# A second accumulator and a second chain of waits for the scatter-adds of a mixture of experts

## The chip, the cores and the metric

The kernel runs on one core of one Trainium2 chip. The metric is the device time of one execution in microseconds (us), the median of several runs; lower is better. A profiled execution, taken separately, gives the trace from which all durations here are read.

## What is computed

One transformer layer on 2 x 1024 rows of width 512, in float32. After a modulated layer norm comes causal attention with 16 heads, and then a mixture of 64 experts. The second half is the one that matters here:

```
scores = softmax(x @ gate_w.T)
topk_w, topk_idx = top_k(scores, 6)
# each expert takes at most 128 rows
g = silu(buf @ w_gate)          # [64, 128, 352]
u = buf @ w_up
d = (g * u) @ w_down            # [64, 128, 512]
y = sum over the 6 choices of topk_w * d
y = y + silu(h @ sh_gate.T) * (h @ sh_up.T) @ sh_down.T
x = x + gb * y
```

Each expert's weights are three matrices of 512 x 352 floats. Each of its up to 128 result rows of 512 floats has to be added to one of the 2048 rows of the output.

## The kernel before

The program is a sequence of blocks, and in each block every engine has an instruction stream of its own, ordered by semaphores alone.

The first block makes the modulation and the first layer norm. The second is attention: for each of 4 groups of heads and 2 batches, TensorE projects q, k and v, and forms scores and their products. Q and k are split in two parts, which SP's queue lays out for the next group by DMA (`lay_parts`, L548). Ahead of its loop over the groups, SP fills `slot_dram`, the table that says which row sits in which slot of which expert, with the number of an unused row (L582). The fill counts on `init_out`, on which SP waits at the block's end (L586).

The third block makes the output projection, the second norm, the shared expert, the routing and the scatter of row numbers into `slot_dram`. It writes the base of the result (the residual and the shared expert's part) into `out`, and the normed rows into `h2_dram`. In its end the first expert's weights are loaded and the rows of the first four experts are gathered.

The last block is the expert loop, over experts e = 0 to 63, unrolled by 4 (u = e mod 4).

- SP loads the weights of expert e into one of four buffers, in three DMAs (`load_expert`, L938, L939, L941), as soon as the down product of expert e - 4 is done.
- TensorE in step e forms the gate half of expert e (L1432), turns the hidden values of e - 1 (L1445) and the gathered rows of e + 1 (L1425), forms the up half of e, and the down product of e - 1 (L1458).
- ScalarE applies Silu to the gate half (L1504) and rounds the split parts; VectorE forms the lower parts, and weighs the result of expert e - 2 into `dsc[u]` (L1539, L1548), which raises `d_out`.
- POOL in step e gathers the rows of expert e + 4 from `h2_dram` by an indirect DMA (`gather`, L961), copies the row numbers of e into `add_idx[u]` (L1402), waits for `d_out`, waits until the scatter-add of expert e - 1 has landed (`added`), and issues the scatter-add of e: an indirect DMA which adds 128 rows of 2 KB to rows of `out` (L1408). Rows of two experts can be the same row of `out`, so two scatter-adds into one array must not be under way together.

POOL's DMAs, gathers and scatter-adds alike, go through one software queue (q0 in the profile); SP's go through a hardware queue (q1).

Of the kernel before, what the change touches and what calls it, by code (L numbers as in the profile page):

```python
# [22 lines left out]
P = 128  # L23
F32 = mybir.dt.float32
# [4 lines left out]
ALU = mybir.AluOpType  # L29
AX_X = mybir.AxisListType.X  # L30

B, S, D = 2, 1024, 512
T = B * S
KD = D // P
NT = T // P
# [8 lines left out]
E, F, TOPK, CAP = 64, 352, 6, 128  # L44
# [13 lines left out]
UNROLL = 4  # L58
# [26 lines left out]
def build(nc, x, wqkv, bqkv, wo, bo, gatew, wgu, wd, shgu, shd, c, wmod, out):  # L85
# [3 lines left out]
    h2_dram = nc.dram_tensor("h2_dram", [TD, D], F32, kind="Internal").ap()  # L89
    oT_dram = nc.dram_tensor("oT_dram", [D, T], F32, kind="Internal").ap()  # L90
    slot_dram = nc.dram_tensor("slot_dram", [CAP * E, 2], F32, kind="Internal").ap()
    h2_rows = h2_dram.rearrange("(t p) d -> p t d", p=P)
    oT_cols = oT_dram.rearrange("(k p) t -> p k t", p=P)

    with ExitStack() as ctx:
        def sb(name, shape, dt=F32, scope=ctx):
            return scope.enter_context(nc.sbuf_tensor(name, shape, dt))

        def sem(name):
            return ctx.enter_context(nc.semaphore(name))  # L100

        def wait_alone(eng, what, value):

            eng.wait_ge(what, value)
            eng.nop(nofuse=True)  # L105
# [9 lines left out]
        zeros = sb("zeros", [P, D])  # L115
# [54 lines left out]
        init_out = sem("init_out")  # L170
# [12 lines left out]
        with nc.Block() as block:  # L183
            @block.sync
            def _(sp):
                sp.dma_start(cT, c).then_inc(c_in, 16)

                def load_mod(n):
                    if n >= WM_BUFS:
                        sp.wait_ge(mod_mm, n - WM_BUFS + 1)  # L190
                    sp.dma_start(wm[n % WM_BUFS], wmod[MODS[n]]).then_inc(wm_in[n % WM_BUFS], 16)

                for b in range(B):
                    sp.dma_start(xs[:, b * TB:(b + 1) * TB, :], x_rows[:, b * TB:(b + 1) * TB, :])\
                        .then_inc(x_in[b], 16)
                    load_mod(2 * b)
                    load_mod(2 * b + 1)
                sp.dma_start(bq[:, :, :], bqkv).then_inc(small_in, 16)
                sp.dma_start(boT[:, :], bo).then_inc(small_in, 16)
                load_mod(4)  # L200
                load_mod(5)
                sp.dma_start(wg[:, :, :], wqkv[0].rearrange("p (a c) -> p a c", c=P)).then_inc(wg_in, 16)

                n_rows = 0
                for r, m in enumerate(ROWS):
                    sp.wait_ge(mod_out, MODS.index(m) + 1)
                    sp.wait_ge(mod_fix, FIXES[m])
                    for b in range(B):
                        for part in range(B):
                            sp.dma_start(rowsB[part * HALF:(part + 1) * HALF, r, b, :],  # L210
                                         mod_row[b * HALF:(b + 1) * HALF, m, :]).then_inc(rows_out, 16)
                            n_rows += 1
                sp.wait_ge(small_in, 32)
                sp.wait_ge(rows_out, 16 * n_rows)
# [264 lines left out]
        def pairs(step):  # L479


            def run(eng):
                with eng.Fori(0, NG - 1) as g:
                    for b in range(B):
                        step(g, b, False)
                for b in range(B):
                    step(NG - 1, b, b == B - 1)
            return run

        def successor(g, b):  # L490
            return (g, 1) if b == 0 else (g + 1, 0)
# [56 lines left out]
        def lay_parts(eng, done, splits, b, laid, heads=range(HG)):  # L548

            for part, buf, which in ((0, qs[b], (0, 0, 1, 1)), (1, ks[b], (0, 1, 0, 1))):  # L550
                eng.wait_ge(done, splits + 2 * (part + 1))
                for h in heads:
                    for row, lo in enumerate(which):
                        src = (part_lo if lo else part_hi)[part]
                        eng.dma_start(buf[row * HD:(row + 1) * HD, h, :].bitcast(F32),
                                      src[h * HD:(h + 1) * HD, :]).then_inc(laid, 16)

        with nc.Block() as block:
            @block.sync
            def _(sp):  # L560
                def load_w(g):
                    sp.dma_start(wg[:, :, :], wqkv[g].rearrange("p (a c) -> p a c", c=P)).then_inc(wg_in, 16)

                def step(g, b, last):
                    it = g * B + b
                    if not last:
                        lay_parts(sp, split_next[1], it * SPLITS, successor(g, b)[1],
                                  parts_in[successor(g, b)[1]])
                    if b == 0 and not isinstance(g, int):

                        sp.wait_ge(p_ready, (it + 1) * NP + 6)
                        load_w(g + 1)
                    sp.wait_ge(o_done, START + it * TB + TB)
                    sp.dma_start(oT_cols[:, g, b * S:(b + 1) * S] if isinstance(g, int) else
                                 oT_cols[:, bass.ds(g, 1), b * S:(b + 1) * S].rearrange("p a t -> p (a t)"),
                                 oS[:, b, :]).then_inc(o_stored[b], 16)

                for b in range(B):
                    sp.sem_inc(o_stored[b], DSTART)
                lay_parts(sp, split_first[1], 0, 0, parts_first[0], SP_HEADS)  # L580

                sp.dma_start(slot_dram.rearrange("(p e) w -> p e w", e=E), empty[:, :, :]).then_inc(init_out, 16)  # L582
                pairs(step)(sp)
                for b in range(B):
                    sp.wait_ge(o_stored[b], DSTART + 16 * NG)
                sp.wait_ge(init_out, 16)  # L586

            @block.gpsimd
            def _(pool):
# [357 lines left out]
        def exists(e):  # L947

            return not isinstance(e, int) or 0 <= e < E

        def gather(pool, e, i, u):

            if not exists(e):
                return
            if not isinstance(i, int) or i > 0:
                wait_alone(pool, xe_in[u], i * 16)
            nc.gpsimd.tensor_copy(get_idx[u][:, :], slot_tok[:, bass.ds(e, 1)]).then_inc(get_ready, 1)  # L957
            pool.wait_ge(get_ready, e + 1)  # L958
            if not isinstance(i, int) or i > 0:
                wait_alone(pool, xt_mm, e - UNROLL + 1)  # L960
            pool.indirect_dma_start(  # L961
                out=xe[u], out_offset=None, in_=h2_dram,
                in_offset=bass.IndirectOffsetOnAxis(ap=get_idx[u][:, 0:1], axis=0),
                bounds_check=TD - 1, oob_is_err=True).then_inc(xe_in[u], 16)
# [384 lines left out]
        add_idx = [sb(f"add_idx{u}", [P, 1], U32) for u in range(UNROLL)]  # L1349
# [13 lines left out]
        d_mm = sem("d_mm")  # L1363
        d_read = sem("d_read")
        d_out = sem("d_out")
        added = sem("added")

        FULL_AND_REST = ((P, slice(0, FC - 1)), (FR, slice(FC - 1, FC)))

# [3 lines left out]
        def over_experts(eng, step):  # L1373


            for u in range(UNROLL):
                step(0, u)
            with eng.Fori(1, E // UNROLL - 1) as i:  # L1378
                for u in range(UNROLL):
                    step(i, u)  # L1380
            for u in range(UNROLL):
                step(E // UNROLL - 1, u)

        with nc.Block() as block:
# [11 lines left out]
            @block.gpsimd  # L1396
            def _(pool):
                def step(i, u):
                    e = i * UNROLL + u
                    gather(pool, e + UNROLL, i + 1, u)  # L1400

                    nc.gpsimd.tensor_copy(add_idx[u][:, :], slot_tok[:, bass.ds(e, 1)]).then_inc(add_ready, 1)  # L1402
                    pool.wait_ge(add_ready, e + 1)
                    wait_alone(pool, d_out, e + 1)
                    if exists(e - 1):
                        wait_alone(pool, added, e * 16)

                    pool.indirect_dma_start(  # L1408
                        out=out, out_offset=bass.IndirectOffsetOnAxis(ap=add_idx[u][:, 0:1], axis=0),
                        in_=dsc[u], in_offset=None, compute_op=ALU.add,  # L1410
                        bounds_check=T - 1, oob_is_err=False).then_inc(added, 16)

                over_experts(pool, step)
                pool.wait_ge(added, E * 16)

            @block.tensor
            def _(pe):
# [208 lines left out]
```

## Time and profile before

| what | us |
|---|---|
| median of 3 timed runs | 1538.3 |
| lowest and highest of them | 1533.35, 1543.51 |
| the profiled execution, from its first to its last instruction | 1532.7 |

The profiled execution has only its span on record, not a time taken like those of the timed runs; the span is 5.6 us under their median. The page of the profile cuts the span into 40 equal slices of 38.3 us; busy shares are in tenths. The DMA share is the mean over the core's sixteen DMA engines. It adds up packets' own durations, so it can exceed 1 where packets of two queues wait for each other on an engine.

### The profile page before, as it was taken

Reading aid. Unit: us, or ns where it says so; the run is one execution under the profiler, and the core shown is the slowest. Engines: PE = TensorE matmul, PEld = TensorE weight load, DVE = VectorE, ACT = ScalarE, POOL = GpSimd, SP = SyncE. Lnnn points to the kernel's source line nnn. Section 1 sums busy time; section 2 is a strip of 40 time slices with the busy share of each in tenths; the row PEclk is TensorE's granted clock in tenths of the full one; section 3 lists DMA queues with packets and bytes.
Section 4 is the critical chain, followed back from the end, with each engine's and each line's share of the span. In section 5 each row is a group of like instructions: output and inputs, shape, how many; then the busy total and the mean of one; then the engine's idle time right before and its main releaser. Section 6 shows DMA issues by size and latency. Waiting matters only on the chain. (4 is left out here: it accounts for less than half of the span.)

```text
span 1532.7 us, 25547 instructions
## 1 busy us (share of the span) xinstructions
PE 1373.7 (90%) x8388; PEld 894.0 (58%) x8388; DVE 838.4 (55%) x1628; ACT 584.9 (38%) x1229; POOL 392.9 (26%) x428
## 2 busy tenths in 40 slices
PE   5779989998999998569999999899889998989985
PEld 3346555665656566248474754566666666666653
DVE  4337555564656577454645552455555555555544
ACT  2246556564656666222121300333333333333321
POOL 0110101001010100014142425144443444344432
PEclk9989999999999999769999999899999999999998
DMA  7443414041432400810100021899999999999983
GB/s 302 100 107 78 101 41 111 36 111 44 104 77 62 112 16 15 308 56 29 55 28 28 28 85 29 318 333 308 312 310 306 324 299 322 296 328 307 321 276 71
DMA packets 79743, 248.96 MB, mean 162 GB/s; under 512 B 13600, under 2 KB 13984, under 8 KB 70304
## 3 DMA queue, kind: packets, MB, share of 16 engines
q1 hardware_dynamic: 61776, 212.77, 42.6%
q0 software_dynamic: 17872, 34.96, 10.3%
q8 instruction: 55, 0.90, 0.3%
q14 instruction: 40, 0.33, 0.1%
HBM read 182.79 MB, written 29.79 MB: 139 GB/s over the span
## 5 line engine op out<-in xcount | busy, mean ns | idle before, releaser
L753 DVE TENSOR_REDUCE arena<-psum 128x1 f32<-128x128 f32 (+7 forms) x256 | 192.1, 754 | 150.8 <-PE psum L641 148.3
L1432 PE MATMUL psum<-arena 128*128 128x352 f32 x768 | 244.7, 461 | 0.0
L714 ACT ACTIVATE arena<-psum,arena 128x128 f32<-128x128 f32 (+7 forms) x256 | 189.8, 742 | 115.0 <-DVE arena L753 111.4
L624 PE MATMUL psum<-hT,wg 128*128 128x512 f32 x384 | 186.9, 615 | 9.6 <-PEq L183 7.7
L1432 PEld LDWEIGHTS psum<-arena 128*128 128x128 f32 x768 | 142.7, 191 | 66.3 <-issue 1.3
L1016 POOL DMA_INDIRECT slot_dram<-entry,dest_u x96 | 96.6, 1006 | 319.2 <-DVE tok_id L1314 291.2
L1408 POOL DMA_INDIRECT out<-arena,add_idx x64 | 104.8, 1638 | 277.1 <-DMA out<-arena,add_idx 229.2
L651 PE MATMUL psum<-ident,arena 128*128 128x128 f32 x1152 | 173.2, 276 | 2.4 <-ACT arena L531 1.9
L639 PE MATMUL psum<-ks,qs 128*128 128x512 f32 (+3 forms) x384 | 151.3, 453 | 16.5 <-issue 6.8
L1504 ACT ACTIVATE arena<-psum 128x352 f32<-128x352 f32 x64 | 29.6, 463 | 308.9 <-PE psum L1432 308.9
L1528 DVE TENSOR_TENSOR guT_lo<-psum,guT_hi 128x256 fp32r<-128x256 f32 (+1 forms) x128 | 39.6, 351 | 189.8 <-ACT guT_hi L1497 189.8
L531 ACT COPY arena<-psum 128x512 f32<-128x512 f32 (+2 forms) x192 | 101.7, 530 | 82.2 <-PE psum L651 81.3
L651 PEld LDWEIGHTS psum<-ident,arena 128*128 128x128 f32 x1152 | 123.4, 141 | 9.3 <-issue 3.1
L539 POOL CAST arena<-arena 128x512 fp32r<-128x512 f32 x28 | 17.1, 610 | 391.1 <-ACT arena L505 322.9
L624 PEld LDWEIGHTS psum<-hT,wg 128*128 128x128 f32 x384 | 68.5, 196 | 66.3 <-issue 62.5
L639 PEld LDWEIGHTS psum<-ks,qs 128*128 128x128 f32 x384 | 64.5, 192 | 62.2 <-issue 46.4
L531 DVE COPY arena<-psum 128x128 f32<-128x128 f32 (+3 forms) x192 | 92.5, 482 | 12.2 <-PE psum L651 12.2
L664 PE MATMUL psum<-arena 128*32 128x128 f32 x2304 | 94.4, 279 | 3.7 <-DVE arena L763 3.0
L1458 PE MATMUL psum<-wd_hi,guT_hi 128*128 128x512 f32 (+1 forms) x192 | 93.0, 485 | 1.3 <-DVE guT_lo L1528 1.3
L1425 PE MATMUL psum<-ident,late_a 128*128 128x128 f32 x256 | 42.4, 289 | 53.2 <-DMA late_a<-h_dram,get_idx 46.3
L1062 PE MATMUL psum<-arena 128*128 128x512 f32 x192 | 88.8, 608 | 1.4 <-DVE arena L1174 1.4
L1539 DVE SCALAR_TENSOR_TENSOR arena<-psum,arena,rowsB 128x512 f32<-128x512 f32 x128 | 89.4, 738 | 0.4 <-PE psum L1458 0.4
(164 smaller groups left out, 2237.8 us busy)
## 6 DMA issues: line engine op xcount, KB each, us to landing
arena<-wgu SPq DMA_DIRECT2D x48, 1408.0 KB, 7.0
arena<-wd SPq DMA_DIRECT2D x48, 512.0 KB, 7.6
late_b<-wgu SPq DMA_DIRECT2D x16, 1408.0 KB, 7.1
qs<-arena SPq DMA_DIRECT2D x124, 128.0 KB, 2.4
ks<-arena SPq DMA_DIRECT2D x124, 128.0 KB, 2.4
arena<-wd SPq DMA_DIRECT2D x48, 192.0 KB, 9.5
late_b<-wd SPq DMA_DIRECT2D x16, 512.0 KB, 7.6
arena<-wmod SPq DMA_DIRECT2D x6, 1024.0 KB, 12.8
```

Of the source, the lines that this page charges most:

```text
L531: ins = nc.scalar.copy(dst, src) if mine == 0 else nc.vector.tensor_copy(dst, src)
L624: last = nc.tensor.matmul(psum[:, p_bank(r, p), :], wg[:, k * 3 + part, :], hT[:, k, b * S + n * GN:b * S + (n + 1) * GN], start=(k == 0), ...
L639: nc.tensor.matmul(s[:, a:e], qs[b][:, h, i * P:(i + 1) * P], ks[b][:, h, a:e], start=True, stop=(e < w))
L651: last = nc.tensor.transpose(psum[:, BANKS[m % 2], (j - j0) * P:(j - j0 + 1) * P], prob[:, n % 4, j * P:(j + 1) * P], ident[:, :])
L664: last = nc.tensor.matmul(psum[h * HD:(h + 1) * HD, O_BANK, 0:P], v[b][:, j, h * HD:(h + 1) * HD], pT[:, i % 2, h, j * P:(j + 1) * P], sta ...
L714: nc.scalar.activation(prob[:, n % 4, 0:w], s_bank(n)[:, 0:w], ACT.Exp, bias=low[:, i % 2, h:h + 1], scale=-1.0, accum_out=den[:, i % 2, h ...
L753: nc.vector.tensor_reduce(low[:, i % 2, h:h + 1], s_bank(n)[:, 0:(i + 1) * P], AX_X, ALU.min)\
L1016: pool.indirect_dma_start(out=slot_dram, out_offset=bass.IndirectOffsetOnAxis(ap=dest_u[:, t, k:k + 1], axis=0), in_=entry[:, t, k, :], in ...
L1408: pool.indirect_dma_start(out=out, out_offset=bass.IndirectOffsetOnAxis(ap=add_idx[u][:, 0:1], axis=0), in_=dsc[u], in_offset=None, comput ...
L1432: last = nc.tensor.matmul(psum[:, 2 + up, 0:F], xeT[u % 2][:, k, :], wgu_s[u][:, k, up * F:(up + 1) * F], start=(k == 0), stop=(k == KD - 1))
L1458: last = nc.tensor.matmul(psum[:, 4 + u % 2, :], guT_parts[u % 2][x][0:w, k, :], wd_parts[u % 2][y][0:w, k, :], start=(k == 0 and (x, y) = ...
L1539: i_ = nc.vector.scalar_tensor_tensor(out=part_sum[b], in0=psum[:, 4 + u % 2, :], scalar=w_row[:, b, bass.ds(e, 1)], in1=rowsB[:, 2, b, :] ...
```

## The change

A second array of 2048 x 512 floats, `odd_dram`, is set to zero by sixteen stores of 256 KB on SP's queue, ahead of SP's loop in the attention block. In the expert loop the experts of even number add into `out` as before, those of odd number into `odd_dram`. Each of the two has its own semaphore, so a scatter-add waits for the scatter-add two experts back instead of the one before it. After the loop POOL waits for both chains, and one DMA on its queue adds `odd_dram` to `out`, from DRAM to DRAM, viewed as 512 rows of 8 KB.

```
+    odd_dram = nc.dram_tensor("odd_dram", [T, D], F32, kind="Internal").ap()
+    odd_rows = odd_dram.rearrange("(t p) d -> p t d", p=P)
...
                 sp.dma_start(slot_dram.rearrange("(p e) w -> p e w", e=E), empty[:, :, :]).then_inc(init_out, 16)
+                for t in range(NT):
+                    sp.dma_start(odd_rows[:, t, :], zeros[:, :]).then_inc(init_out, 16)
                 pairs(step)(sp)
...
-                sp.wait_ge(init_out, 16)
+                sp.wait_ge(init_out, 16 * (1 + NT))
...
-        added = sem("added")
+        added = [sem("added_even"), sem("added_odd")]
+        sums = (out, odd_dram)
+        merged = sem("merged")
...
                     wait_alone(pool, d_out, e + 1)
-                    if exists(e - 1):
-                        wait_alone(pool, added, e * 16)
+                    if exists(e - 2):
+                        wait_alone(pool, added[u % 2], (i * (UNROLL // 2) + u // 2) * 16)

                     pool.indirect_dma_start(
-                        out=out, out_offset=bass.IndirectOffsetOnAxis(ap=add_idx[u][:, 0:1], axis=0),
+                        out=sums[u % 2], out_offset=bass.IndirectOffsetOnAxis(ap=add_idx[u][:, 0:1], axis=0),
                         in_=dsc[u], in_offset=None, compute_op=ALU.add,
-                        bounds_check=T - 1, oob_is_err=False).then_inc(added, 16)
+                        bounds_check=T - 1, oob_is_err=False).then_inc(added[u % 2], 16)

                 over_experts(pool, step)
-                pool.wait_ge(added, E * 16)
+                for chain in added:
+                    wait_alone(pool, chain, E // 2 * 16)
+                pool.dma_start(out.rearrange("(r c) d -> r (c d)", c=4), odd_dram.rearrange("(r c) d -> r (c d)", c=4),
+                               accum_op=ALU.add, max_dma_last_dim=4 * D).then_inc(merged, 16)
+                pool.wait_ge(merged, 16)
```

## Rows read from the trace of the kernel before

**Rows 1.** The page's 40 slices: DMA share in tenths, and GB/s.

```profile
DMA  7443414041432400810100021899999999999983
GB/s 302 100 107 78 101 41 111 36 111 44 104 77 62 112 16 15 308 56 29 55 28 28 28 85 29 318 333 308 312 310 306 324 299 322 296 328 307 321 276 71
```

**Rows 2.** The chain of waits in time: start us, us, what; first and last of 54.

```profile
1006.59 7.83 DMA out<-arena,add_idx
1014.51 0.54 issue
...
1462.11 7.28 DMA out<-arena,add_idx
```

**Rows 3.** Waits, 1000 to 1460 us: who, for whom: us in total, times, longest.

```profile
POOL out L1408 <- DMA out<-arena,add_idx: 206.3, 52, 5.4
...
PE psum L1425 <- DMA late_a<-h_dram,get_idx: 40.6, 44, 2.2
```

**Rows 4.** POOL's timeline, 1204 to 1214 us: start, duration, instruction [idle before, releaser].

```profile
1204.70 1.61 POOL L1408 DMA_INDIRECT out<-arena,add_idx  x1 [3.40 <-DMA out<-arena,add_idx]
...
1207.41 1.28 POOL L961 DMA_INDIRECT late_a<-h_dram,get_idx  x1 [0.90 <-POOL get_idx L957]
1208.69 0.66 POOL L1402 COPY add_idx<-slot_tok 128x1 uint32 x1
1213.07 1.61 POOL L1408 DMA_INDIRECT out<-arena,add_idx  x1 [3.71 <-DMA out<-arena,add_idx]
```

**Rows 5.** The chain of waits near the loop's end: down products of two experts.

```profile
1488.73 2.13 PE psum L1458 x9
...
1496.36 2.08 PE psum L1458 x9
```

**Rows 6.** DMA queues, 1100 to 1400 us: packets, MB, share of 16 engines.

```profile
DMA packets 26057, 93.32 MB, mean 311 GB/s; under 512 B 2763, under 2 KB 2763, under 8 KB 21594
...
q1 hardware_dynamic: 18358, 75.31, 71.8%
q0 software_dynamic: 7699, 18.01, 26.3%
```

**Rows 7.** SP's timeline: the last part of the weight loads of experts 5 and 7.

```profile
989.31 0.34 SPq L941 DMA_DIRECT2D arena<-wd  x1
...
1004.48 0.34 SPq L941 DMA_DIRECT2D arena<-wd  x1
```

**Rows 8.** DMA issues, that part for experts 5, 6, 7: us to landing.

```profile
arena<-wd SPq DMA_DIRECT2D x1, 192.0 KB, 9.4
...
arena<-wd SPq DMA_DIRECT2D x1, 192.0 KB, 10.7
...
arena<-wd SPq DMA_DIRECT2D x1, 192.0 KB, 11.5
```

**Rows 9.** Windows: length, engines' busy time, then PEclk, DMA share, GB/s.

```profile
966.00:986.00 20.00, 20.00 (x76) 13.44 (x75) 7.31 (x13) 8.14 (x16) 0.40 (x2) 0.90 1.02 382
990.00:1016.00 26.00, 24.10 (x104) 17.02 (x103) 15.25 (x27) 9.47 (x21) 9.25 (x11) 1.00 1.02 333
1526.80:1529.20 2.40, 0.00 (x0) 0.00 (x0) 0.00 (x0) 0.00 (x0) 0.00 (x0) 0.50 0.84 109
...
958.00:963.00 5.00, 0.00 (x0) 0.00 (x0) 0.00 (x0) 0.00 (x0) 0.00 (x0) 0.67 0.57 211
```

**Rows 10.** Line 1504 from 1000 us on: count, duration ns, first and last start.

```profile
L1504 ACT ACTIVATE arena<-psum x59: 463/463/465, 1005.6 to 1508.4; 128x352 f32<-128x352 f32 x59
```

**Rows 11.** Timeline, 1517 to 1526 us: the last result and the last scatter-add.

```profile
1518.61 0.69 DVE L1548 TENSOR_TENSOR arena<-arena 128x512 f32<-128x512 f32 x1
...
1524.72 1.57 POOL L1408 DMA_INDIRECT out<-arena,add_idx  x1 [3.77 <-DMA out<-arena,add_idx]
```

**Rows 12.** SP's timeline in the attention block, 83 to 104 us.

```profile
83.27 0.58 SPq L582 DMA_DIRECT2D slot_dram<-empty  x1
103.09 1.14 SPq L555 DMA_DIRECT2D qs<-arena  x2
```

## The prediction

> **What bounds the kernel now.** I read the page's slices first [rows 1]. From slice 25 on, some 990 us to the end, the expert loop runs: there the DMA line stands at 9 and the GB/s line near 310. The page alone thus names a full resource. The chain of waits, read next, names another: from 1006.59 us to 1462.11 us it is one scatter-add after another, 53 repeats of "DMA out<-arena,add_idx, about 7.8 us" and 0.8 us of issue [rows 2]. (1462.11 - 1006.59) / 53 = 8.60 us per expert. The list of waits of that stretch says who is held: the scatter's issue on POOL waits 206 us for the scatter before it, and TensorE waits 41 us for gathered rows [rows 3]. POOL's timeline links the two: scatter at 1204.70, index copy, gather at 1207.41, then nothing until the scatter has landed and the next one starts at 1213.07 [rows 4]. A gather stands behind the scatter that POOL holds, so a late scatter is a late gather and a late transpose on TensorE. The bound is the chain scatter, landing, scatter.
>
> Is anything close behind it? I asked two things.
>
> TensorE: near the end, when few weights are left to load, the down products of two successive experts start at 1488.73 and 1496.36, 7.63 us apart, with no wait between them [rows 5]. That is its floor.
>
> DMA: from 1100 to 1400 us the two queues' packets fill 71.8% + 26.3% = 98.1% of the sixteen engines, and move 93.32 MB [rows 6]. 300 / 8.60 = 34.9 experts, so 2.67 MB each, of which 2.16 MB are weights (3 x 512 x 352 floats). The packets of one expert thus take 0.981 x 8.60 = 8.43 us. Some of that is time in which packets of two queues stand in each other's way, so it is an upper price. That the engines are really near their limit shows just as the loop starts. Weight loads are then still issued at TensorE's pace, the last part of each at 989.31, 996.90 (a row left out) and 1004.48, 7.6 us apart, but take 9.4, 10.7 and 11.5 us to land [rows 7, 8]. They land (1004.48 + 11.5 - 989.31 - 9.4) / 2 = 8.6 us apart: at 7.6 us per expert DMA falls behind by up to 1 us each time.
>
> So the chain is the bound by only a little, and what comes next is DMA, not TensorE.
>
> **The change, part by part.**
>
> Two chains. A scatter now waits for the scatter two experts back. That one has two periods, over 16 us, to land, where a landing takes some 7.8 us [rows 2]: the wait of 206 us goes [rows 3]. POOL's own work in a step runs from 1204.70 to the end of the index copy, near 1209.4, under 5 us of 8.6 [rows 4], so POOL does not become the bound. What stays on POOL is the wait for the expert's result; behind it is queued the gather for the expert five ahead, and TensorE waits for that.
>
> What is late next is the weights. Price per expert, c, from both sides. Lower: weights almost alone, from 966 to 986 us, move at 382 GB/s, so 2.16 MB take 5.66 us [rows 9]; scatter and gather add 0.263 x 8.60 = 2.26 us [rows 6]; 7.92 us together. Upper: 8.43 us from above, or the landing spacing of 8.6 us. Between lies the stretch with the same mixture and a backlog, 990 to 1016 us: 333 GB/s [rows 9], which makes 2.67 / 0.333 = 8.03 us. I take c = 8.2 us, between 8.03 and 8.43, the two rows with the same mixture.
>
> The loop: the activation that closes the first half of each expert's product has 59 records from 1005.6 (expert 5) to 1508.4 (expert 63) [rows 10]: 58 periods in 502.8 us, 8.67 each, two hitches included. At c = 8.2 they are 58 x (8.67 - 8.2) = 27 us shorter. Besides, expert 5's weights landed at 989.31 + 9.4 = 998.7 [rows 7, 8] and were first used near 1003, half a matmul series before 1005.6; these 4 us of lead are used up too. Together 31 us, and in general 58 x (8.67 - c) + 4.
>
> The tail: the last result is ready at 1518.61 + 0.69 = 1519.3, but its scatter starts at 1524.72, behind the one before it [rows 11]. In the new order it waits only for expert 61's, and can start near 1520: 4.8 us less.
>
> The merge: 4.19 MB are added from DRAM to DRAM after both chains have landed, and nothing covers it. No row shows such a transfer. A plain store of 1 MB to DRAM keeps the engines 0.57 x 5 = 2.85 us busy, so 4 MB take 11.4 us. A scatter-add of 256 KB with no other traffic keeps them 0.84 x 2.4 = 2.02 us [rows 9]; sixteen of those make 32.3 us. An adding transfer reads its target as well, so I take two plain passes, 22.8 us, which lies between. Its rows are 8 KB where the scatter's are 2 KB, and the scatter's short burst has a slow start, both reasons to stay below 32. Start and landing: the last scatter-add starts at 1524.72 [rows 11] and its data moves from 1526.8 to 1529.2 [rows 9], so 2.1 us ahead, and I allow 0.6 us for its landing. Merge: 25.5 us, ends 14 and 35.
>
> The Trainium skill ("DMA: Bandwidth & Descriptors", section "Anatomy of one DMA — SWDGE (gpsimd) path") fits a transfer issued by GpSimd as 2.0 us plus its bytes over 436 GB/s, by estimate 11.6 us for 4.19 MB; the sum would then be 1514 us. The rows speak against it here: a scatter-add of the same bytes cost 2.8 times the engine time of a plain store.
>
> The zeros: sixteen stores of 256 KB on SP's queue. SP issues the slot table's fill at 83.27 and then nothing until 103.09 [rows 12]. Sixteen issues at the 0.58 us of that row are 9.3 us and end near 93; the data, 11.4 us by the store's price, lands by 98. The q and k parts issued from 103.09 follow behind it, so nothing waits: 0 us. If that gap were not there, it would cost up to 11 us. The final wait on SP has hundreds of us to spare, and the index arithmetic of the two counters is a few register operations in POOL's idle time: 0.
>
> Sum: -31 - 4.8 + 25.5 = -10.3 us. The profiled execution's span is 1532.7, 5.6 us below the median of 1538.3; I carry that difference unchanged: 1538.3 - 10.3 = 1528 us.
>
> **The rivals.**
>
> TensorE becomes the bound. If DMA loses less between queues once it is never idle, the period falls to 7.63 us: 58 x (8.67 - 7.63) = 60 us less, -60 - 4.8 + 25.5 = -39: 1499 us. For it: the sum of the parts, 7.92, is not far off. Against it: the landing times that grow at 7.6 us [rows 8].
>
> DMA is already full, so c = 8.6, the landing spacing itself. Place: the weight queue. Price: the loop gains only 58 x 0.07 + 4 = 8 us, the tail 4.8, and the merge takes 25.5: +13, 1551 us, slower. The point from which it decides is where 58 x (8.67 - c) + 4 + 4.8 equals 25.5, c = 8.38. For it: shares of 98 to 102% [rows 6, 9]. Against it: 333 GB/s in one stretch, where the loop's mean is 311.
>
> [...]
>
> The change doesn't do what it says: the scatters still follow one another, since both chains leave through POOL's one software queue, and a gather queued behind two scatters lands as late as now. Then only the merge and the tail count: -4.8 + 25.5, 1559 us. Against it: the wait is on the issue, not in the queue, and with no other traffic the data of a scatter takes 2.4 us [rows 9], far less than the 7.8 to its landing.
>
> **How the numbers follow.** One per cent, 15 us, is about what a measurement of this kernel tells from no change. The forecast, c from 8.0 to 8.43, gives 1518 to 1541 and gets 0.55; TensorE's floor 0.21; full DMA 0.15; no overlap 0.09. Below 1523 lie all of the second and the part of the first with c under 8.12, some 0.17: faster 0.38. Above 1554 lie the last case and the third with a dear merge (35 us, 1560), and a little of the first: slower 0.17. The rest, 0.45, is within 1%. The range runs from TensorE's floor to the full DMA with a merge somewhat dearer than taken: 1498 to 1556. The forecast's own is 1510 to 1548.
>
> **What would show it.** Right: in the loop POOL's scatter waits for the vector engine's result, not for a scatter; scatter issues lie about 8.2 us apart; TensorE or the scalar engine now waits for weight loads, which land over 12 us after issue; the chain of waits runs through weight loads; and one transfer from odd_dram of about 23 to 26 us stands alone at the end. Wrong: a TensorE without waits at 7.6 us (the first rival); a period still at 8.6 us with weights late (the second) or with the scatter wait still there (the third); a merge outside 14 to 35 us; attention that ends later than before, which would mean that the zeros are not covered.

## The result and the profile after

| | before | after |
|---|---|---|
| median of 20 runs each, us | 1536.0 | 1531.8 |
| lowest and highest, us | 1531.7, 1549.5 | 1522.9, 1537.3 |
| profiled execution, span, us | 1532.7 | 1529.6 |

The ratio after to before is 0.996, with a 95% interval of 0.9942 to 0.9978: 3 to 9 us faster, under 1%. Ratios lie near the quotients of the means and not of the medians, because executions of one kernel fall into two groups: of the 20 of before, 14 took 1531.7 to 1538.3 us and six 1541.2 to 1549.5.

The chain of waits is a different one. In the loop it now goes, over and over, from a scatter-add's issue on POOL to the landing of the gather issued behind it, and from there through TensorE, ScalarE and VectorE to a later scatter-add (start us, duration us, what; the first and last lines show one turn):

```profile
1069.10 2.15 POOL odd_dram L1414
...
1072.35 9.00 DMA late_a<-h_dram,get_idx
...
1081.40 0.66 PE psum L1435 x4
1082.05 2.37 PE psum L1442 x8
1084.42 2.08 PE psum L1468 x9
1086.50 2.38 PE psum L1442 x8
...
1091.79 0.70 DVE arena L1558
...
1093.48 2.06 POOL out L1414
```

One such turn spans three experts, since POOL issues two other scatter-adds in between: 24.4 us, 8.1 per expert. Of these, 3.3 us go to the gather's start, 9.0 to its landing and 12.1 to TensorE, ScalarE, VectorE and POOL's next issue.

The waits from 1016 to 1460 us answer to [rows 3]. No scatter-add waits for another one any more: POOL waits for VectorE's result. TensorE still waits for gathered rows, and it waits for no weights:

```profile
POOL out L1414 <- DVE arena L1558: 97.9, 26, 5.1
POOL odd_dram L1414 <- DVE arena L1558: 91.2, 27, 4.5
...
PE psum L1435 <- DMA late_a<-h_dram,get_idx: 19.0, 29, 1.5
```

POOL's timeline shows scatter-adds 7.6 us apart here, where two stood 8.4 us apart [rows 4], and the gather 3.1 us behind the scatter-add, against 2.7:

```profile
1207.21 2.06 POOL L1414 DMA_INDIRECT out<-arena,add_idx  x1 [3.63 <-DVE arena L1558]
...
1210.32 1.07 POOL L965 DMA_INDIRECT late_a<-h_dram,get_idx  x1 [0.84 <-POOL get_idx L961]
...
1214.81 1.61 POOL L1414 DMA_INDIRECT odd_dram<-arena,add_idx  x1 [3.22 <-DVE arena L1558]
```

The DMA queues from 1100 to 1400 us move 6.6% more than before [rows 6]. The issue rows (last number: median us to landing) show what that does to the single transfer: a gather now lands after 8.7 us, where the median over the loop before was 5.6:

```profile
DMA packets 27834, 99.46 MB, mean 332 GB/s; under 512 B 2960, under 2 KB 2960, under 8 KB 23097
...
q1 hardware_dynamic: 19537, 80.04, 75.9%
q0 software_dynamic: 8297, 19.42, 26.2%
...
late_a<-h_dram,get_idx POOLq DMA_INDIRECT x37, 8.7
```

The activation that marks the experts, as in [rows 10], from expert 5 on:

```profile
L1514 ACT ACTIVATE arena<-psum x59: 463/463/465, 1015.3 to 1484.6; 128x352 f32<-128x352 f32 x59
```

That is 58 periods in 469.3 us, 8.09 each, against 502.8 us and 8.67. But expert 5 comes 9.7 us later than before, so the loop is entered late.

The tail (timeline, then the window of the transfer): the last scatter-add starts one microsecond after its result, not five [rows 11], and then the joining transfer stands alone.

```profile
1494.80 0.69 DVE L1558 TENSOR_TENSOR arena<-arena 128x512 f32<-128x512 f32 x1
...
1496.50 1.57 POOL L1414 DMA_INDIRECT odd_dram<-arena,add_idx  x1 [0.89 <-POOL add_idx L1408]
1501.99 1.96 POOL L1422 DMA_DIRECT2D out<-odd_dram  x1 [3.91 <-DMA odd_dram<-arena,add_idx]
```

```profile
1503.50:1526.00 22.50, 0.00 (x0) 0.00 (x0) 0.00 (x0) 0.00 (x0) 0.45 (x1) 0.50 1.03 186
```

Last landings are at 1524.72 + 4.7 = 1529.4 before and 1496.50 + 4.9 = 1501.4 after, both from the landing times of that one issue. So the two executions differ by:

| part | before | after | difference, us |
|---|---|---|---|
| start to expert 5 | 1005.6 | 1015.3 | +9.7 |
| expert 5 to expert 63 | 502.8 | 469.3 | -33.5 |
| expert 63 to the last landing | 21.0 | 16.8 | -4.2 |
| last landing to the end | 3.3 | 28.2 | +24.9 |
| sum | 1532.7 | 1529.6 | -3.1 |

**Where the 9.7 us ahead of the loop come from.** The zeros themselves lie where the prediction put them, and the parts of q issued after them are not late [rows 12]:

```profile
83.80 0.58 SPq L584 DMA_DIRECT2D slot_dram<-empty  x1
84.42 10.24 SPq L586 DMA_DIRECT2D odd_dram<-zeros  x16
102.78 10.94 SPq L557 DMA_DIRECT2D qs<-arena  x16
```

Attention ends as early as before: TensorE's last product of it ends at 609.8 us, before at 610.2. The delay grows in the third block, whose code is the same. Windows of that block, before (the last three numbers are granted TensorE clock, DMA share, GB/s):

```profile
640.00:680.00 40.00, 20.22 (x85) 14.38 (x83) 28.44 (x65) 5.82 (x10) 0.00 (x0) 0.62 0.32 110
720.00:760.00 40.00, 38.53 (x136) 18.88 (x135) 25.17 (x60) 6.21 (x10) 1.64 (x2) 1.00 0.16 53
800.00:840.00 40.00, 40.00 (x123) 18.37 (x123) 23.99 (x58) 5.32 (x8) 5.37 (x6) 1.00 0.07 26
880.00:920.00 40.00, 38.90 (x133) 23.12 (x132) 22.07 (x55) 4.04 (x6) 9.10 (x10) 0.96 0.23 81
```

and after:

```profile
640.00:680.00 40.00, 20.24 (x86) 14.59 (x85) 28.24 (x65) 5.04 (x9) 0.00 (x0) 0.57 0.31 107
720.00:760.00 40.00, 38.53 (x132) 20.52 (x131) 23.64 (x53) 6.21 (x10) 0.00 (x0) 0.91 0.08 25
800.00:840.00 40.00, 38.53 (x129) 19.79 (x128) 24.03 (x58) 6.21 (x10) 0.00 (x0) 0.91 0.07 26
880.00:920.00 40.00, 37.42 (x130) 21.03 (x129) 24.33 (x59) 6.72 (x10) 0.37 (x1) 0.91 0.17 57
```

A granted clock of 0.91 over 40 us means that part of the stretch ran at the lower level, 1.2 GHz instead of 2.4. TensorE was idle for the same 1.5 us in the window from 720 us in both, yet its clock fell in only one of them. One wait differs ahead of that, TensorE's at the third block's start for the output projection's weights, before and after:

```profile
PE psum L1036 <- DMA late_b<-wo: 11.6, 1, 11.6
```

```profile
PE psum L1040 <- DMA late_b<-wo: 12.0, 1, 12.0
```

From the end of attention to the first transposes of the loop, before and after (length, then TensorE's busy time and matmuls):

```profile
610.24:963.20 352.96, 306.42 (x1160) 194.00 (x1160) 171.56 (x361) 59.71 (x81) 102.17 (x104) 0.93 0.21 74
```

```profile
609.78:973.15 363.37, 317.02 (x1160) 200.78 (x1160) 171.26 (x361) 59.72 (x81) 101.94 (x104) 0.90 0.21 72
```

TensorE runs the same number of matmuls in both, and is idle for 46.5 and 46.3 us. Its busy time differs by 10.6 us, at a mean granted clock of 0.93 and 0.90. So the whole delay is TensorE's slower clock.

The experiments took up two questions: what bounds the loop now, and whether the zeros bring the late clock.

### The profile page after: what moved, and what is told of

Same layout as the page of the kernel before. It is cut to its first block and busy times, and to the rows that moved or that the text cites. A ratio compares the mean times of both kernels' runs of the same rounds, so it can differ in the third digit from the quotient of the medians.

```text
span 1529.6 us, 25537 instructions
## 1 busy us (share of the span) xinstructions
PE 1374.7 (90%) x8388; PEld 897.9 (59%) x8388; DVE 836.6 (55%) x1628; ACT 583.4 (38%) x1229; POOL 385.9 (25%) x429
## 5 line engine op out<-in xcount | busy, mean ns | idle before, releaser
L1414 POOL DMA_INDIRECT out<-arena,add_idx x32 | 66.8, 2088 | 140.0 <-DVE arena L1558 134.2
L643 PEld LDWEIGHTS psum<-ks,qs 128*128 128x128 f32 x384 | 64.4, 191 | 63.1 <-issue 46.3
L1066 PE MATMUL psum<-arena 128*128 128x512 f32 x192 | 93.4, 634 | 1.4 <-DVE arena L1178 1.4
L1414 POOL DMA_INDIRECT odd_dram<-arena,add_idx x32 | 63.9, 1998 | 108.1 <-DVE arena L1558 102.9
```

Of the source, the lines that this page charges most:

```text
L643: nc.tensor.matmul(s[:, a:e], qs[b][:, h, i * P:(i + 1) * P], ks[b][:, h, a:e], start=True, stop=(e < w))
L1414: pool.indirect_dma_start(out=sums[u % 2], out_offset=bass.IndirectOffsetOnAxis(ap=add_idx[u][:, 0:1], axis=0), in_=dsc[u], in_offset=None ...
```

## The experiments

Loop lengths below are from the first to the last of the 64 activations; the kernel before has 970.1 to 1508.4, 538.3 us, and the changed one 979.7 to 1484.6, 504.9 us.

**1. The zeros alone.** Before, plus

```
+                for t in range(NT):
+                    sp.dma_start(odd_rows[:, t, :], zeros[:, :]).then_inc(init_out, 16)
```

> The kernel before, plus the second array and its sixteen zeroing stores, which nothing reads. Theory: the stores lie in a gap of SP's queue and cost nothing, so the time is that of before within 0.3%. Rival: the later blocks of the changed kernel ran some 10 us late in its profile because of the zeros (their traffic shifts TensorE's clock); then this kernel is 6 to 10 us slower than before, and the expert loop starts late in its profile too.

Measured: 1544.6 us, ratio 1.002, interval 0.998 to 1.006. By time alone this decides nothing. Its profile, one execution and the longest of the ten, takes the rival's side: TensorE waits 11.9 us for `wo`, and the loop starts late.

```profile
L1508 ACT ACTIVATE arena<-psum x64: 463/463/467, 981.9 to 1523.6; 128x352 f32<-128x352 f32 x64
```

**2. The joining transfer alone.** As 1, with one chain and

```
                 pool.wait_ge(added, E * 16)
+                pool.dma_start(out.rearrange(...), odd_dram.rearrange(...), accum_op=ALU.add, ...).then_inc(merged, 16)
+                pool.wait_ge(merged, 16)
```

> The kernel before, with the zeros and with the joining transfer at the end, but one chain of scatter-adds as before (the second array stays zero). Theory: the transfer's price stands alone and is 25 us (28.2 us from the last scatter's landing to the end in the changed kernel's profile, against 3.2 before): about 1561 us, ratio 1.016. Rival: a part of those 25 us comes from traffic of the two chains that is still under way; then clearly less, 15 to 20 us.

Measured: 1567.3 us, ratio 1.020 (1.013 to 1.027), which is 1.8% or 27 us above experiment 1 by the ratios and 23 by the medians. The intervals leave some 10 us either way, so the times alone don't exclude the rival's 15 to 20. The profile does: the transfer lands 24.4 us after its issue here and 24.3 in the changed kernel. It has its full price without the two chains.

**3. Two chains without the transfer.** The changed kernel less those lines.

> The changed kernel without the joining transfer (the output lacks the odd experts' part). Theory: two chains alone are worth 33 us in the loop and 4 in the tail, less what the clock costs ahead of the loop: 25 us less than the changed kernel, about 1507 us, ratio to before 0.980 to 0.984. Rival: the loop gains less than the one profile showed, since weights bound it in most executions; then 0.99.

Measured: 1506.4 us, ratio 0.978 (0.970 to 0.986). Against 0.996 that is again 1.8%, 27 us, known no better. The loop takes 503.7 us, like the changed kernel's: the gain of the two chains shows in a second profile too.

**4. Two chains, gathers one expert earlier.** The changed kernel with

```
-                    gather(pool, e + UNROLL, i + 1, u)
+                    gather(pool, e + UNROLL + 1, i + 1 + (u + 1) // UNROLL, (u + 1) % UNROLL)
...
+                gather(pool, UNROLL, 1, 0)
-                over_experts(pool, step)
+                over_experts(pool, step, 2)
```

POOL's last two groups of experts are written out behind its loop, so that the last gathers stay in range.

> The changed kernel with each gather issued one expert earlier on POOL (expert e+5 instead of e+4 ahead of the scatter-add of e). Theory: what bounds the changed loop is the ring result, scatter issue, gather issue behind it, gather landing of 8.7 us, transpose; the earlier gather has a whole period of slack, TensorE's wait for gathered rows goes, and the period falls from 8.09 to about 7.8 us: some 15 us less than the changed kernel, about 1517 us. Rival: DMA's rate is the bound (its share is 102%); then weights become late instead, the period stays at 8.0 to 8.1 us and the time at 1530 to 1533.

Measured: 1513.0 us, ratio 0.986 (0.978 to 0.993), from four runs of which two lie at 1506.5 and two near 1520; the first was profiled. The loop takes 980.3 to 1458.8, 478.5 us, 26 less than the changed kernel's. TensorE has no wait left that counts: this is the longest one for a transfer among the waits from 1016 to 1440 us.

```profile
PE psum L1444 <- DMA arena<-wd: 0.3, 1, 0.3
```

The gathers land even later, and nobody minds; DMA moves more than in either stretch of this mixture that the prediction rested on, 311 and 333 GB/s (whole loop's gathers: landing; then 1100 to 1400 us):

```profile
DMA to landing us min/median/max: 3.4/9.0/10.6
```

```profile
DMA packets 29827, 106.00 MB, mean 353 GB/s; under 512 B 3186, under 2 KB 3186, under 8 KB 24815
```

The theory holds and was too timid: it said 7.8 us per expert, and 300 us x 2.67 MB / 106.0 MB make 7.56, at TensorE's floor as the prediction read it (7.63).

**5. One chain, gathers one expert earlier.** The same edit on the kernel before.

> The kernel before with each gather issued one expert earlier, and one chain of scatter-adds as before. Theory: the chain scatter, landing, scatter sets the period, the late gather is only how TensorE feels it; the period stays near 8.6 us and the time within 0.5% of before. Rival: the gather's delay is the whole harm, and the scatter-adds would keep up alone once rows arrive early; then the period falls towards 7.63 us, 1480 to 1500 us, and the second array was not needed.

Measured: 1526.7 us, ratio 0.993 (0.990 to 0.995). The loop takes 973.0 to 1501.3, 528.3 us. The 0.7% is more than expected, but the rival falls: POOL's wait for the scatter-add before stays (waits from 1016 to 1430 us), and a new one grows, VectorE for the index copy that POOL makes late.

```profile
POOL out L1409 <- DMA out<-arena,add_idx: 214.2, 47, 5.8
DVE arena L1550 <- POOL add_idx L1403: 94.3, 43, 3.6
```

So the chain did set the period before, and an early gather alone doesn't lift it.

**6. Less traffic.** The changed kernel with

```
-            sp.dma_start(d_w[:, 0:FC - 1, :], wd[e, 0:(FC - 1) * P, :].rearrange(...)).then_inc(w_in[u], 16)
-            sp.dma_start(d_w[0:FR, FC - 1, :], wd[e, (FC - 1) * P:F, :]).then_inc(w_in[u], 16)
+            full = isinstance(e, int) and e < UNROLL
+            n, m = (P, FR) if full else (16, 16)
+            sp.dma_start(d_w[0:n, 0:FC - 1, :], wd[e, ...].rearrange(...)[0:n]).then_inc(w_in[u], 16)
+            sp.dma_start(d_w[0:m, FC - 1, :], wd[e, (FC - 1) * P:(FC - 1) * P + m, :]).then_inc(w_in[u], 16)
```

> The changed kernel with most of the down weights left out of the loads from expert 4 on (16 rows of 128 and of 96 are loaded, so the output is wrong; 1.54 MB per expert in place of 2.16). Theory: gathers take 8.7 us to land because the DMA engines are full; with a quarter of the traffic gone they land in 5 to 7 us, and the period falls to TensorE's 7.63 us, so about 1505 us. Rival: the landing of a gather is set by POOL's software queue, behind the scatter-add issued just ahead of it; then it stays above 8 us, and the period at 8.0 to 8.1.

Measured, in a single run: 1505.9 us; the loop takes 983.4 to 1459.2, 475.8 us, TensorE's floor. The gathers, issued where the changed kernel issues them, land in 6.1 us:

```profile
DMA to landing us min/median/max: 3.4/6.1/9.0
```

Either remedy, an earlier gather or a quicker landing, takes the loop to the floor. So the ring of scatter-add, gather and landing bounds the changed kernel, and the traffic of the weights is what stretches it.

**7 and 8. Two chains by halves of the columns**, without and with early gathers. Two VectorE operations in the third block make the row numbers of the halves; apart from that, it is the kernel before with

```
+        out_halves = out.rearrange("t (h d) -> (t h) d", h=2)
-                    if exists(e - 1):
-                        wait_alone(pool, added, e * 16)
-                    pool.indirect_dma_start(out=out, ...).then_inc(added, 16)
+                    for n in range(2):
+                        if exists(e - 1):
+                            wait_alone(pool, added[n], e * 16)
+                        pool.indirect_dma_start(out=out_halves, ... in_=dsc[u][:, n * (D // 2):(n + 1) * (D // 2)], ...).then_inc(added[n], 16)
```

> The kernel before, but each scatter-add is split into two, one for the left and one for the right 256 columns of out, each with a chain of waits of its own; no second array, no zeros, no joining transfer. Theory: the left half of the next expert can be issued while the right half of this one lands, so the chain's period falls below 8.6 us to that of the gather ring, 8.0 to 8.2 us, and no merge is paid: 1503 to 1515 us. Rival: rows of 1 KB cost the DMA engines and POOL as much per row as rows of 2 KB (twice the issues of 1.6 us on POOL), and the period stays at 8.6 us or above: 1540 us or more.

> The same two chains by halves of the columns, and each gather issued one expert earlier. Theory: the period falls to TensorE's floor of 7.63 us as with two arrays and early gathers, without the 25 us of the merge: 1478 to 1490 us. Rival: the two issues on POOL and the shorter rows hold the period at 8.0 us or more: 1503 us or more.

Measured: 1552.3 us, ratio 1.009 (1.005 to 1.014), and with early gathers 1531.5 us, ratio 0.997 (0.994 to 1.001). Both rivals win. Half the bytes land hardly sooner, 7.5 us in the median of 1100 to 1400 us against 7.7, so the chain of one half is as long as that of the whole; and the gather stands behind two issues, 4.8 us after the first:

```profile
1204.46 1.59 POOL L1413 DMA_INDIRECT out<-arena,add_idx  x1 [1.70 <-DMA out<-arena,add_idx]
1206.58 1.55 POOL L1413 DMA_INDIRECT out<-arena,add_idx  x1 [0.53 <-issue]
...
1209.29 1.12 POOL L962 DMA_INDIRECT late_a<-h_dram,get_idx  x1 [0.95 <-POOL get_idx L958]
```

Not all of experiment 7's excess need come from that: its loop also has stretches, from 1290 to 1300 us for one, where the granted clock was 0.66. Neither has zeros, and their loops start at 971.7 and 968.5.

**9. The second array with one store of 256 KB.** Experiment 1 with `range(1)` in place of `range(NT)`.

> The kernel before with the second array and one of the sixteen zeroing stores (256 KB), nothing else. If the traffic of 4 MB in the attention block brings the late clock, this is the kernel before: loop entered near 970 us, no half-clock stretches near 727, 805 and 884 us, time within 0.3%. If the array's presence brings it, the loop starts near 980 us and the times gather near 1545 us as often as those of the kernel with all zeros.

Measured: 1535.8 us, ratio 0.998 (0.995 to 1.002). Two of its twelve runs lie near 1545 us or above, six of ten in experiment 1, but also eight of the 17 of before beside it, so the times don't separate the two. The profile does: the wait for `wo` and the loop's start are those of before, which points to the traffic and not the array:

```profile
PE psum L1040 <- DMA late_b<-wo: 11.5, 1, 11.5
```

```profile
L1508 ACT ACTIVATE arena<-psum x64: 464/464/465, 969.6 to 1505.5; 128x352 f32<-128x352 f32 x64
```

**10. The changed kernel with late zeros.** The stores leave the attention block and go into SP's loop of the third block:

```
                     if it:
                         store_rows(it - 1)
+                    for t in range(it * GT, (it + 1) * GT):
+                        sp.dma_start(odd_rows[:, t, :], zeros[:, :]).then_inc(init_out, 16)
```

> The changed kernel with nothing else altered than the place of the sixteen zeroing stores, in SP's loop of the third block. Theory: the zeros in the attention block are the part of the change that costs the 8 to 10 us ahead of the expert loop; here the loop is entered near 971 us, its period stays at 8.1 us and the merge at 25 us, so the time is 1521 to 1525 us, ratio 0.988 to 0.992. Rival: the stores cost as much in the third block, or the two-chain loop runs worse when entered at another moment; then 1530 us or more.

Measured: 1522.3 us, ratio 0.991 (0.987 to 0.995), as expected. The clock from 720 to 760 us is 1.00 again, the wait for `wo` 11.6 us, and the loop starts where it did before:

```profile
720.00:760.00 40.00, 38.53 (x137) 18.93 (x137) 25.15 (x60) 6.21 (x10) 1.36 (x2) 1.00 0.20 69
```

```profile
L1515 ACT ACTIVATE arena<-psum x64: 464/464/467, 970.3 to 1468.6; 128x352 f32<-128x352 f32 x64
```

The loop is shorter too, 498.3 us against 504.9, which was not expected: only a part of what this profile gains is the earlier start.

**11. Early gathers and late zeros together**, the best version.

> Two arrays, early gathers, and the sixteen zeroing stores moved from the attention block to SP's loop in the third block, four per group of rows, where the DMA share is under 0.3. Theory: all six profiles of kernels with the zeros at 84 us show extra stretches at half TensorE clock near 727, 805 and 884 us and enter the expert loop 8 to 12 us late, the three others of kernels without them and the one of before do not; if the stores in the attention block are the cause, this kernel enters the loop near 972 us and takes about 1505 us or less in most runs. Rival: the second array itself (where the other arrays come to lie) is the cause; then the loop still starts near 980 us and the times are those of the version with early zeros, 1506 to 1522 us.

Measured: 1508.5 us, ratio 0.980 (0.976 to 0.984): the loop starts at 971.3, as the theory had it, and the time is 29 us under the runs of before beside it. It is 3.5 us above the 1505 that the theory gave, with one of six runs below that, and lies within the rival's range; the start of the loop is what speaks against the rival. The loop takes 489.1 us, 11 longer than in experiment 4. TensorE now waits for weights by up to 0.8 us at a time (waits from 1016 to 1440 us), so what the early start gave was partly given back:

```profile
PE psum L1445 <- DMA arena<-wd: 5.0, 9, 0.8
PE psum L1445 <- DMA late_b<-wd: 2.3, 7, 0.5
```

## Why the prediction came out near, point by point

The forecast was 10 us faster, 1528 us, within 1%; measured were 4 us by the medians and 6 by the ratio. In the two profiles the loop gave 33.5 us instead of 31, the tail 4.2 instead of 4.8, the merge cost 24.9 instead of 25.5, and the entry into the loop 9.7 instead of 0: 3.1 us faster, where 10.3 were forecast. The range was wide enough for this. That the loop came within 2.5 us was luck, since its price was right for a reason that was wrong.

- **What bounds the kernel before** was right: the chain of scatter-adds. With it gone the loop is 33.5 us shorter; without it, early gathers alone gave 0.7% (experiment 5).
- **"What is late next is the weights"** was wrong. They land about 11.3 us after issue and nobody waits for them. Late is the gather, behind the scatter-add that POOL holds until VectorE's result. The prediction named that queue, and left it without a price. The profile after has the terms: one turn over three experts takes 24.4 us, of which the landing is 9.0, and the median landing went from 5.6 to 8.7 us.
- **The price c = 8.2 us per expert** came out as 8.09, but not for its reason. The 4 us of lead that the weights were to use up came to nothing, as nobody waits for them, and the shorter period made up for it. As a price of DMA it was wrong at both ends: with early gathers the engines brought each expert in 7.6 us, below the lower bound of 7.92. So the landings 8.6 us apart [rows 7, 8] were no capacity. Nor was a share of 98% at 311 GB/s, for the share was 104.5% at 353. The lower bound added 2.26 us for scatter and gather, a share taken while both queues were busy; 7.56 less the 5.66 for weights leaves 1.9. In its stretch of 1518 to 1541 us the 1518 belongs to c = 8.03 by its own formula; 8.0 gives 1516.
- **DMA is already full**, the rival on the slower side, falls with that: in experiment 4 the same queues moved 13% more, 353 GB/s against 311, so the engines were not full before.
- **TensorE becomes the bound**, the other rival, is what experiments 4 and 6 reach, by an edit that the change doesn't hold.
- **The tail**: 4.8 us forecast, 4.2 measured.
- **The merge**: 25.5 us forecast, 24.9 in the profile, 27 by experiments 2 and 3, give or take some 10. Two plain passes gave the right size: 186 GB/s, half of what plain loads reach here. The Trainium skill's fit of 2.0 us plus bytes over 436 GB/s ("DMA: Bandwidth & Descriptors", section "Anatomy of one DMA — SWDGE (gpsimd) path") gave 11.6 us, and the measurement decides against using it for an adding transfer. The reason given for staying below the scatter-add's price, longer rows, doesn't hold: the transfer went in packets of some 2 KB, like the scatter-add's (DMA from 1501 to 1529 us).

```profile
DMA packets 2066, 4.19 MB, mean 150 GB/s; under 512 B 18, under 2 KB 18, under 8 KB 2066
```

- **"The zeros ... so nothing waits: 0 us"** is the step that failed by the most. In their own block they are hidden, as forecast, and the forecast's sign for a miss, attention that ends later, did not show. But with them the wait for `wo`, 500 us later, is 0.4 us longer, and from there TensorE's clock falls in more places: 9.7 us between the two profiles, whose mean granted clocks are 0.967 and 0.956, and 0.5% (8 us) between the ratios of experiment 10 and the changed kernel. All six profiles with sixteen early stores wait 11.8 to 12.0 us for `wo` and enter the loop at 979.7 to 983.4 us; the seven without them, the kernel before among them, wait 11.5 or 11.6 and enter at 968.5 to 973.0. But each profile is one execution, and a low mean clock also comes without zeros: of the 67 executions of before beside the experiments, 27 took over 1540 us, all but one at a mean granted clock of 0.962 or less, and the other 40 took at most 1538.6. Where in the program their clock fell is not on record. What moving the zeros changes is how often it happens: 18 of 20 executions of the changed kernel have a mean clock of 0.952 to 0.956, against four of twelve in experiment 10. So it is shown that the early zeros bring the lower clock more often, and not that they are its only cause. Why `wo` lands later, so long after the stores, stays open, and so does why the clock falls in one execution and not in another at idle times of equal length.

## What to carry to other kernels

When a chain of waits is cut, walk the queue of the engine that held it and price what stands behind the wait: here the gather, and moving it one expert earlier was worth 16 us by the ratios and 19 by the medians (experiment 4), about three to four times what the change brought. A DMA share near 100% need not be the engines' capacity: here 98% went with 311 GB/s and 104.5% with 353. And a step that nothing waits for can still go with a lower clock in a later stage, so compare the stages that a change doesn't touch as well, and in more than one execution.

## What the runs showed of the hardware

- An adding DMA from DRAM to DRAM, written with rows of 8 KB, moved 4.19 MB in 2066 packets of some 2 KB, in 24.3 us from issue to landing, at 186 GB/s. It was alone under way, and the DMA share was 1.03: a share above 1 needs no second queue.
- Scatter-adds of 128 rows land after 7.7 us with 2 KB rows and after 7.5 us with 1 KB rows in the loaded loop (before and experiment 7): halving the bytes hardly changed it.
- With two chains, the landing time of the same gather of 256 KB rose with the traffic: 6.1, 8.7 and 9.0 us in the median at 272, 332 and 353 GB/s (experiment 6, after, experiment 4). Traffic is not all, for before took 5.6 us at 311 GB/s.
- Before and after run the same 1160 matmuls from attention's end to the loop, with 46.5 and 46.3 us of idle time, in 353.0 and 363.4 us: the mean granted clock was 0.93 and 0.90.
